# Cross attention with DMA-placed operands, and a band cut out of the exponentials

## The diff under test

- The selecting matmuls go. SyncE's queue copies hi and lo from SBUF to SBUF, 12 DMAs for the keys and 12 for the queries of each pair, into every fourth row of qk, which now holds all four steps of a pair.
- Projections use ps_small; ps_scores has two banks for each half of the heads, so one reduction covers two heads; ps_sT is a single buffer of two banks.
- VectorE copies each step's output to raw; once a pair, DMAs gather the denominators, ScalarE takes 1/d by Ln and Exp, DMAs spread the reciprocals, and one multiplication divides the whole pair (on GpSimd in the first stage, on VectorE in the second).
- In the second stage the band is added to the untransposed scores alone. GpSimd sets the exponentials outside the band to zero by eight affine selects a step.
- The output and gate matmuls move to later steps.

```diff
-        qk = [sb(f"qk{v}", [P, 2, E], F32R) for v in two]
+        qk = [sb(f"qk{v}", [P, UNITS, 2, E], F32R) for v in two]
         qm = sb("qm", [P, E], F32R)
         mx = [sb(f"mx{v}", [P, 2, P], F32R) for v in two]
         pT = [sb(f"pT{v}", [P, 4, 2 * KW]) for v in two]
+        raw = [sb(f"raw{v}", [P, UNITS, E]) for v in two]
         den = sb("den", [P, E])
         lnden = sb("lnden", [P, E])
         rec = sb("rec", [P, E])
-        on = [sb(f"on{v}", [P, 2, E]) for v in two]
+        rec_rows = sb("rec_rows", [P, UNITS, E])
+        on = sb("on", [P, UNITS, E])
         gated = sb("gated", [P, 2, E])
-        ps_scores = [ps(f"ps_scores{v}", [P, 512]) for v in two]
-        ps_sT = [ps(f"ps_sT{v}", [P, 2, 2 * E]) for v in two]
+        ps_scores = [ps(f"ps_scores{v}", [P, 2, 512]) for v in two]
+        ps_sT = ps("ps_sT", [P, 2, 512])
...
+            def move_operands(c, at, which):
+
+                pair, v = c.body * 2 + at, at % 2
+                waits_apart(sp, core.passed, (lo_ready, 2 * pair + (2 if which == 0 else 1)))
+                if not (is_first(c) and at < 2):
+                    waits_apart(sp, core.passed, (sT_filled, 8 * pair - 8))
+                for u in range(UNITS):
+                    for part, source in enumerate((hi, lo, hi) if which == 0 else (hi, hi, lo)):
+                        sp.dma_start(every_fourth_row(qk[v][:, u, which, :].bitcast(F32), part),
+                                     source[v][ROW * u:ROW * u + ROW, which, :].bitcast(F32))\
+                          .then_inc(ops_loaded[v], 16)
...
+            def gather_denominators(c, at):
+
+                pair, v = c.body * 2 + at, at % 2
+                waits_apart(sp, core.passed, (out_freed, c.number(OUT, "O", 4 * at + 3) + 2))
+                waits_apart(sp, core.passed, (ln_ready, pair))
+                for u in range(UNITS):
+                    sp.dma_start(den[ROW * u:ROW * u + ROW, :], every_fourth_row(raw[v][:, u, :], 1))\
+                      .then_inc(den_loaded, 16)
+
+            def spread_reciprocals(c, at):
+
+                pair = c.body * 2 + at
+                waits_apart(sp, core.passed, (rec_ready, pair + 1))
+                waits_apart(sp, core.passed, (on_ready, pair))
+                for u in range(UNITS):
+                    sp.dma_start(every_fourth_row(rec_rows[:, u, :], 0), rec[ROW * u:ROW * u + ROW, :])\
+                      .then_inc(rec_loaded, 16)
...
-            def operands(c, j):
-
-                u, v = j % UNITS, (j // UNITS) % 2
-                fill(SMALL, c.number(SMALL, "QK", j))
-                pe.wait_ge(lo_ready, 2 * (c.body * 2 + j // UNITS) + 2)
-                pe.wait_ge(hi_ready, 2 * (c.body * 2 + j // UNITS) + 2)
-                for which in two:
-                    pe.matmul(ps_small[:, which * E:(which + 1) * E], sel[:, u, 2 * which, :], hi[v][:, which, :],
-                              start=True, stop=False)
-                    mm = pe.matmul(ps_small[:, which * E:(which + 1) * E], sel[:, u, 2 * which + 1, :],
-                                   lo[v][:, which, :], start=False, stop=True)
-                mm.then_inc(small_filled, 1)
-
             def queries_and_maxima(c, j):
                 u, v = j % UNITS, (j // UNITS) % 2
-                pe.wait_ge(scores_freed, c.number(SCORES, "S", j, 3) + 1)
+                pe.wait_ge(scores_freed, c.number(SCORES, "S", j, 1) + 1)
                 fill(SMALL, c.number(SMALL, "QM", j))
-                pe.matmul(ps_small[:, 0:E], sel[:, u, 0, :], hi[v][:, 0, :], start=True, stop=False)
+                pe.matmul(ps_small[:, 0:E], ident_r[:, :], qk[v][:, u, 0, :], start=True, stop=False,
+                          skip_group_check=True)
                 for half in two:
-                    pe.matmul(ps_small[:, half * P:(half + 1) * P], mx[j % 2][:, half, :], ident_r[:, :],
-                              start=False, stop=False, skip_group_check=True)
-                pe.matmul(ps_small[:, 0:E], sel[:, u, 1, :], lo[v][:, 0, :], start=False, stop=True)\
-                  .then_inc(small_filled, 1)
+                    mm = pe.matmul(ps_small[:, half * P:(half + 1) * P], mx[j % 2][:, half, :], ident_r[:, :],
+                                   start=False, stop=True, skip_group_check=True)
+                mm.then_inc(small_filled, 1)
 
             def add_band
...
+            def scores_bands(c, j, duo):
+
+                fill(SCORES, c.number(SCORES, "S", j, duo))
                 if second:
                     for m in two:
-                        add_band(ps_scores[m])
+                        add_band(ps_scores[duo][:, m, :])
+
+            def scores(c, j, duo):
+
+                u, at = j % UNITS, j // UNITS
+                v = at % 2
+                if u == 0 and duo == 0:
+                    pe.wait_ge(ops_loaded[v], 2 * OPERAND_LOADS * (c.body + at // 2 + 1))
                 for half in two:
                     for m in two:
                         r = slice(ROW * (2 * duo + m), ROW * (2 * duo + m) + ROW)
-                        mm = pe.matmul(ps_scores[m][:, half * KW:(half + 1) * KW],
-                                       qk[j % 2][r, 0, half * P:(half + 1) * P],
-                                       qk[j % 2][r, 1, base(half):base(half) + KW], start=not second, stop=True,
+                        mm = pe.matmul(ps_scores[duo][:, m, half * KW:(half + 1) * KW],
+                                       qk[v][r, u, 0, half * P:(half + 1) * P],
+                                       qk[v][r, u, 1, base(half):base(half) + KW], start=not second, stop=True,
                                        skip_group_check=True)
-                        if half:
-                            mm.then_inc(scores_filled, 1)
+                mm.then_inc(scores_filled, 1)
+
+            def scores_T_room(c, j, duo):
+
+                wait(pe, exp_ready, 2 * c.step(j) + duo)
 
             def scores_T(c, j, duo):
 
-                wait(pe, exp_ready, 2 * c.step(j) + duo - 1)
-                if second:
-                    for m in two:
-                        add_band(ps_sT[duo][:, m, :])
+                u, v = j % UNITS, (j // UNITS) % 2
+                if duo == 0:
+                    pe.wait_ge(small_freed, c.number(SMALL, "QM", j) + 1)
                 for half in two:
                     for m in two:
                         r = slice(ROW * (2 * duo + m), ROW * (2 * duo + m) + ROW)
-                        mm = pe.matmul(ps_sT[duo][:, m, half * KW:(half + 1) * KW],
-                                       qk[j % 2][r, 1, half * P:(half + 1) * P],
-                                       qm[r, base(half):base(half) + KW], start=not second, stop=True,
+                        mm = pe.matmul(ps_sT[:, m, half * KW:(half + 1) * KW],
+                                       qk[v][r, u, 1, half * P:(half + 1) * P],
+                                       qm[r, base(half):base(half) + KW], start=True, stop=True,
                                        skip_group_check=True)
                 mm.then_inc(sT_filled, 1)
...
                 for j in range(BODY):
                     at, u = divmod(j, UNITS)
                     more = not (is_last(c) and j == BODY - 1)
-                    if u == project_at(second) and not (is_last(c) and at == 1):
-                        project(c, at + 1, (at + 1) % 2)
-                    if u == 1 and not (is_last(c) and at == 1):
-                        project_v(c, at + 1, (at + 1) % 2)
-                    if u == 1 and not (is_first(c) and at == 0):
-                        output(c, at - 1)
-                    if second and u == 2 and not (is_first(c) and at == 0):
-                        gate_output(c, at - 1)
+                    queries_and_maxima(c, j)
                     if more:
-                        operands(c, j + 1)
+                        scores_bands(c, j + 1, 0)
+                    scores_T_room(c, j, 0)
+                    if more:
+                        scores(c, j + 1, 0)
+                    scores_T(c, j, 0)
                     if not (is_first(c) and j == 0):
                         values(c, j - 1)
-                    queries_and_maxima(c, j)
+                    if u == 3 and not is_last(c):
+                        project(c, "Pk", at + 2)
+                    if u == 0 and not (is_last(c) and at == 1):
+                        project(c, "Pq", at + 1)
+                    if u == 1 and not (is_last(c) and at == 1):
+                        project_v(c, at + 1)
                     if more:
-
-                        pe.wait_ge(small_freed, c.number(SMALL, "QK", j + 1) + 1)
-                        scores(c, j + 1, 0)
-                    pe.wait_ge(small_freed, c.number(SMALL, "QM", j) + 1)
-                    scores_T(c, j, 0)
-                    scores_T(c, j, 1)
+                        scores_bands(c, j + 1, 1)
+                    scores_T_room(c, j, 1)
                     if more:
```

(222 more changed lines are left out.)

185 lines of the change are left out of this document (74 added, 111 removed).

## The computation

```python
# first: x (64, 64, 256), context (64, 64, 256); 8 heads of 8 channels, 256 positions
q, k, v = Wq x + bq, Wk ctx + bk, Wv ctx + bv          # 64x64 weights, over the channels
q, k = rope(q), rope(k)
p = softmax(q @ k.T / sqrt(8))                         # 256 x 256 a head
x = x + Wo (p @ v) + bo

# second: self attention in a band, |i - j| <= 64, then a gate
q, k, v = split(x.T @ w_in.T + b_in)
p = softmax(where(band, q @ k.T / sqrt(8), lowest))
o = (p @ v) @ w_out.T + b_out
x = x + (relu(o) * ctx) @ w_ct + b_ct
```

## Where the time went without the edit

| what | value |
|---|---|
| time, median of 3 runs | 4678.58 us (4671.59 to 4692.64) |
| the profiled execution's own time | 4674.2 us |
| its span | 4672.1 us |
| busy share of the span: TensorE, weight loads, VectorE, ScalarE, GpSimd | 86%, 59%, 49%, 43%, 19% |
| mean granted TensorE clock | 0.877 |
| one step of the first / second cross attention | 6.86 us / 6.82 us (windows 640 to 1000 us and 3700 to 4000 us) |
| one DMA issue on SyncE's queue (a context tile, 128 KB), issue to landing | 0.33 us, 2.0 us |
| L1040, L1042 on GpSimd, 128x256: cast, subtraction | 0.397 us, 0.727 us |

### Profiler output for the unedited kernel

How to read it: one execution, slowest core, us unless ns; L and a number is a source line. 1 busy time by engine, 2 the same in 40 slices (tenths; PEclk the granted TensorE clock), 3 DMA queues, 4 the chain that set the end, 5 groups by cost and what they waited for, 6 DMA issues and landing times. The chain is left out here.

```text
span 4672.1 us, 80334 instructions
## 1 busy us (share of the span) xinstructions
PE 4007.8 (86%) x27413; PEld 2778.2 (59%) x27414; DVE 2293.5 (49%) x4683; ACT 2020.3 (43%) x4150; POOL 874.3 (19%) x1173
## 2 busy tenths in 40 slices
PE   5887788888879296999999999999699999998765
PEld 3655455555559264566666666666566666667765
DVE  7886466666643744434444444344254455543312
ACT  3443455555541010555555555555255555553111
POOL 1222111111100043322222222222011111110023
PEclk8787688788879555999999999999699999999877
DMA  1000000000000133200000000000000000001034
GB/s 46 0 0 9 14 6 4 4 4 6 4 18 29 56 97 100 74 0 0 0 0 0 0 0 0 0 0 1 16 6 4 6 4 4 4 6 63 29 118 135
DMA packets 84738, 101.55 MB, mean 22 GB/s; under 512 B 12066, under 2 KB 73134, under 8 KB 84640
## 3 DMA queue, kind: packets, MB, share of 16 engines
q1 hardware_dynamic: 75920, 80.44, 5.6%
q0 software_dynamic: 8720, 19.81, 1.6%
HBM read 69.14 MB, written 27.00 MB: 21 GB/s over the span
## 5 line engine op out<-in xcount | busy, mean ns | idle before, releaser
L1916 PE MATMUL d_ps_chunk<-d_w_qkv,d_xT 128*128 128x512 f32 x1536 | 714.2, 599 | 0.6 <-ACT d_xT L1999 0.6
L2118 DVE TENSOR_REDUCE d_ss<-d_sq 128x4 f32<-128x512 f32 x256 | 175.3, 685 | 766.6 <-ACT d_sq L2020 766.6
L1916 PEld LDWEIGHTS d_ps_chunk<-d_w_qkv,d_xT 128*128 128x128 f32 x1536 | 275.9, 191 | 258.1 <-issue 251.4
L1110 DVE TENSOR_REDUCE e_mx<-e_ps_scores 128x2 fp32r<-128x384 f32 x512 | 262.0, 554 | 295.7 <-PE e_ps_scores L865 295.6
L1110 DVE TENSOR_REDUCE b_mx<-b_ps_scores 128x2 fp32r<-128x512 f32 x512 | 330.1, 687 | 114.7 <-PE b_ps_scores L865 114.6
L2016 ACT ACTIVATE d_raw<-d_ps_chunk 128x512 f32<-128x512 f32 x256 | 152.9, 597 | 426.3 <-PE d_ps_chunk L1916 425.8
L1956 PEld LDWEIGHTS d_ps_heads<-d_pn,d_vv 64*128 64x128 f32 x2048 | 244.8, 194 | 98.5 <-issue 73.3
L1956 PE MATMUL d_ps_heads<-d_pn,d_vv 64*128 64x64 f32 x2048 | 262.3, 282 | 5.5 <-DVE d_pn L2139 4.2
L2082 POOL TENSOR_TENSOR d_rr<-d_ms,d_power 128x4 f32<-128x4 f32 x256 | 258.1, 1008 | 21.3
L981 ACT ACTIVATE b_pT<-b_ps_sT 128x1024 f32<-128x1024 f32 x256 | 248.0, 1021 | 4.6 <-PE b_ps_sT L881 4.0
L981 ACT ACTIVATE e_pT<-e_ps_sT 128x768 f32<-128x768 f32 x256 | 207.8, 812 | 88.5 <-PE e_ps_sT L881 72.1
(11 more groups left out here) (314 smaller groups left out, 8140.1 us busy)
## 6 DMA issues: line engine op xcount, KB each, us to landing
e_w_gu<-in_moe_w_gu SPq DMA_DIRECT2D x32, 352.0 KB
moe_rows<-s_rows SPq DMA_DIRECT2D x64, 128.0 KB, 2.0
d_w_qkv<-in_L1a_w_qkv SPq DMA_DIRECT2D x12, 512.0 KB, 9.4
e_w_gu<-in_moe_w_gu SPq DMA_DIRECT2D x8, 768.0 KB
e_w_down<-in_moe_w_down SPq DMA_DIRECT2D x32, 176.0 KB
x_rows<-in_x SPq DMA_DIRECT2D x8, 512.0 KB, 7.3
b_ctx<-in_ctx SPq DMA_DIRECT2D x32, 128.0 KB, 2.0
moe_x<-x_rows SPq DMA_DIRECT2D x1, 4096.0 KB, 13.6
```

Source lines behind the costliest of these rows:

```text
L1110: dve.tensor_reduce(mx[j % 2][:, :, ROW * n + 3 * X_D], ps_scores[n % 2][:, 0:2 * KW].rearrange("p (h k) -> p h k", h=2), AX.X, ALU.max, n ...
L1916: mm = pe.matmul(ps_chunk[c % 2][:, :], xT[q.parity][:, k, :], w_qkv[:, k, c * CHUNK:(c + 1) * CHUNK], start=(k == 0), stop=(k == 1))
L2118: dve.tensor_reduce(ss[c % 2][:, :], sq[c % 2][:, :, :], AX.X, ALU.add).then_inc(ss_ready, 1)
```

## Forecast, written ahead of the run

TensorE's in-order stream bounded both cross attentions; afterwards a loop plus additions, about 5.7 us a step (first) and 5.8 us (second, bound by GpSimd), saves 279 us over 128 steps each: 4400 us, 8 in 10 between 4270 and 4620.

## Measured

Change in run time: +3.6%.

| kernel | time (median) | ratio to before, 95% interval | first stage | second stage | clock first / second |
|---|---|---|---|---|---|
| before | 4678.58 us | | 863.9 us | 873.3 us | 0.82 / 1.00 |
| after | 4853.56 us (4845.66 to 4854.96) | 1.0364 (1.0322 to 1.0406) | 922.4 us | 976.3 us | 0.64 / 0.62 |

The change made the kernel 3.6% slower. A stage's length is here the time from the start of its first exponential to the start of its last (256 in each); the clock is that granted from 700 to 1200 us and from 3700 to 4000 us. The profiled spans differ by 179.9 us (4852.0 - 4672.1). The stages' steps carry 58.5 + 103.0 = 161.5 us of that. 10.5 us more are the tail of the second stage, where the last pair's gathering, reciprocals, spreading and division run with nothing beside them: 21.9 us from the last exponential to the next stage's first load, 11.4 us before.

What follows compares the result with a forecast made beforehand.

Steps and rivals of the forecast that it cites:

- 33 DMA issues for a pair at 0.33 us: SyncE's DMA issues for each pair: new cost of 11 us of some 22, lying beside the loop.
- the loop that sets a step's time: Cross attention step, maxima through exponential to next scores: about 4.4 us in the second stage, 4.9 us in the first.
- projections, clock and DMA waits: Both cross attentions: projections, lost clock and DMA waits add 0.7 to 1 us a step to the loop.
- the band additions: TensorE, second stage: two band additions out of four leave each step's stream, 1.23 us a step.
- GpSimd's selects: Second stage: eight a step take 4.4 us, 5.1 us with GpSimd's other work, 5.8 us with hand-overs, which binds there.
- The reductions: One joined reduction a step in the loop, both halves of the former one: about 1.0 or 1.3 us.
- The named danger: Second stage: selects at twice the time, 9.5 us a step with GpSimd's other work; kernel about 4870 us; slower 0.14.

## Review

### Why the prediction was wrong

The forecast was 4400 us (4270 to 4620), clearly faster; the kernel took 4853.56 us against 4678.58.

**Main cause.** Two bounds came in with the change, and each keeps most of the gain away while the other stands. SyncE's queue issues 33 DMAs for a pair, 0.62 us each where they copy from SBUF to SBUF. In the second stage its round takes 30.6 us (21.6 us of issues and 9.0 us standing still until GpSimd has gated the pair before), against 27.3 us that a pair took before. In the first stage a pair takes 28.9 us in place of 27.1, and SyncE stands still for 7.4 us of it. TensorE, which lost matmuls and gained waits, is granted 0.64 and 0.62 of its clock in place of 0.82 and 1.00. With one operand copy in place of three the kernel took 4655.67 us, with eight idle matmuls added to each step, which raise the clock to 0.77 and 0.78, 4830.78 us, and with both, at a clock of 1.00, 4304.02 us. (The first and the last leave two of three operand copies out, so they are not times of a complete kernel.)

**The DMAs were priced at half and put beside the loop.** The forecast took "33 DMA issues for a pair at 0.33 us", 11 us of some 22, as lying beside the loop that sets a step's time; the price was that of a 128-row load out of DRAM. A copy of 32 rows into every fourth partition of SBUF takes 0.59 us, although it moves a quarter of the bytes; the 33 issues of a pair take 21.6 us. And SyncE's program is in order: it isn't beside the loop but closes one of its own, through reciprocals, division, output and gate. Moving just the context load out of the way of that wait gave 82 us. With the bytes of the copies halved and their number kept, the kernel took 4851.98 us, so the issues are the cost. The Trainium skill, "DMA: Bandwidth & Descriptors", section "Issuing engines are not separate DMA queues", calls the time on the sequencer to initiate a DMA usually small relative to the DMA itself. Here it is 0.59 us beside 1.9 us from issue to landing, and 33 of them with the queue's waits set the length of a pair in the second stage.

**The lost clock was one small item of a sum.** In the forecast projections, clock and DMA waits together got 0.7 to 1 us a step. Steps that began and ended at the half clock took 8.10 us in the second stage, those at the full one 5.11 us; a part of this difference is DMA waits. In the first stage the clock by itself was enough: with a third of the copies, so that SyncE stood still for 310 us in 500, it fell to 0.55 and the stage took 932 us (922 us in the kernel after). The two bounds are not apart either: with eight added matmuls and the whole queue, TensorE stood still for 3.87 us in a step behind a DMA of the queue, and the granted clock went from 1.00 to 0.50. The Trainium skill, "TensorE: Matmul & The Clock Gate", Part 1, says that the default state is throttled and that activity releases the throttle; the traces agree (0.62 as it is, 0.78 with eight added matmuls a step, 1.00 with these and fewer copies).

**Removed TensorE work did not give its full time.** The forecast named the band additions as 1.23 us a step less on TensorE's stream (it calls them two; they are four matmuls), and had room for a lower clock only in its 0.7 to 1 us a step. Taken alone out of the kernel before, these additions gave 23 us of some 158, and the clock fell from 1.00 to 0.91; how the rest divides between clock and waits is open.

**What held.** The loop of maxima, copy, transposed scores, exponential and scores was put at 4.4 us (second stage) and 4.9 us (first), with additions at 5.8 and 5.7 us a step. With one operand copy in place of three and eight matmuls added the steps took 5.39 and 5.37 us, so the sum is near for a kernel without the two bounds. For the second stage that is in part luck: its 5.8 us was put down to GpSimd's selects, but in that run GpSimd was busy for only 319 us in 500, and TensorE waited for its selects 19.8 us in 400, some 0.3 us a step. The reductions were forecast at about 1.0 and 1.3 us and took 0.958 and 1.224 us.

**The named danger was not the real one.** The way to a slower kernel was GpSimd's selects at twice 4.4 us a step; they took 2.9 us, and TensorE's weight loads before the values waited for them 8.4 us in 500. The kernel did end on the slower side, by another way.

Not tried: the same DMAs on two queues, an operand layout that needs fewer of them, and the full clock held with all copies in place. So what the complete kernel would take with both bounds gone stays open.

### What to carry to other kernels

Add up a DMA queue as an engine: issues times the price of that very shape, plus every wait in its program, against the period of the loop that it serves. When a change takes work from TensorE, price the remaining stream at both clock levels: here the clock fell from 1.00 to 0.91 when additions alone were taken out. When two suspects each look guilty, run each fix alone and both together: here 23 and 198 us alone, 550 us together.

### What was unexpected on the hardware

An issue on SyncE's queue did not cost by its bytes: 0.34 us for 128 rows of 1 KB from DRAM, 0.59 us for 32 rows of 1 KB or of 256 bytes from SBUF to SBUF. Which difference between the two (number of rows, step between partitions, source) makes the price was not tried. Work without any use was worth time: eight added matmuls a step made the kernel with a third of the copies 352 us faster (4655.67 to 4304.02). An affine select of 128x256 took GpSimd 0.409 us, little more than its 128x256 cast (0.397 us) and much less than its two-input subtraction (0.727 us).
